# Four conditional residual layers on one core: copies of the low-rank factors moved off SyncE, a reordered start and a reordered hand-over

## The chip, the cores and the metric

The kernel runs on one core of a Trainium2 chip. The metric is the device time of the program in microseconds (us), the median of several runs; lower is better. A core has TensorE (PE in the rows, its weight loads PEld), VectorE (DVE), ScalarE (ACT), GpSimd (POOL) and SyncE (SP). SP computes nothing and only issues DMAs; ACT and POOL issue some too. Each engine takes its own instructions strictly in program order and waits for others on semaphores.

## The reference

`x` has 8 batches of 256 tokens of 1024 features, fp32. Four layers follow, each added to `x`:

```
x = x + x @ W0[id0[b]].T                                                       # L0, a weight picked for each batch
x = x + x @ W1.T + b1 + 2 * (x @ A1[id1[b]]) @ B1[id1[b]]                      # L1, shared weight, rank-16 part
x = x + x @ W2.T + b2 + coeff[b] * (x @ (2*mask[b] - 1))                       # L2, a mask for each batch
x = x + x @ W3.T + b3 + (x @ A3[id3[b]].T) @ B3[id3[b]].T                      # L3, as L1
```

## The kernel before

**Tiling.** The work is done in two groups of four batches (`GROUPS`), each group in two halves `j` of two batches (`PAIR`), so a matmul moves 256 columns (one batch) or 512 (a half). Activations are kept transposed, features on partitions. Every fp32 operand is split into two parts, `hi` (rounded by an ACT copy, line 497) and `lo` (the rest, a DVE subtraction, line 748 for weights), and each product is three matmuls: hi·hi, hi·lo, lo·hi (`three`, lines 1037 to 1039).

**Units.** A weight unit is 128 x 1024 fp32, 512 KB. An own layer (L0 and L2, `own_layer`) works through 32 units, two per output tile `t`, in each group: 24 matmuls of 256 columns a unit. In L0 the unit is a piece of the picked weight. In L2 it is a piece of the mask: ACT turns it into `coeff * (2*mask - 1)` (`sign`, line 528, with the scale and bias taken from `coeff_two` and `coeff_neg`), DVE adds the matching piece of `W2 + 1` (`merge`, line 793), ACT and DVE then split the sum. The pieces of W2 stand in two buffers, `aux`, which POOL refills from memory (`load_w2`, line 421): the load for tile `w` waits until the two units of tile `w-2` are merged. A shared layer (L1 and L3, `shared`) multiplies by one weight in seven block products instead of eight (`A11`, `A12`, `S1` to `S4`, `A22`); `T1` to `T4` are sums of input blocks. Group 0 computes the summed and split weights and POOL spills them (`spill`); group 1 loads them back (`kept_lo`, `kept_hi`).

**Rings.** Raw (later `lo`) weights have 7 slots, `hi` weights 4. SP loads unit `u` when unit `u-7` is done (`slot_free`, line 305). In group 1's shared layers SP issues, for each unit, the `lo` load and then the `hi` load, and the latter waits for unit `u-4`; the next `lo` load stands behind that wait.

**Low-rank part.** In tile `t = LORA_FROM = 10` of each own layer ACT and DVE split the picked factors of the next shared layer. The factor B then has to lie in `lora_b` in 8 groups of 16 partitions. `copy_lora` does that on SP (line 327): 8 DMAs of 64 KB, from `lora_h` to `lora_b`, behind each of the loads of units 28, 29, 30 and 31. Each shared layer's use of `lora_b` waits for all 32.

**Hand-over L1 to L2.** In the last products of L1, ACT and DVE finish the sums of L1 (`finish_sum`), split them as L2's input (`sum_hi`, `sum_lo`), and prepare L2's first units. The order is written out by hand at the end of `shared` on ACT and on DVE. In group 1 the first masks are loaded only after the `hi` load of the last product.

**Start.** ACT issues the 8 input tiles of half 1 (line 715), SP loads the ids, reads four of them (`rows_of`), loads units 0 and 1 and then the 8 tiles of half 0. ACT and DVE split 6 tiles, unit 0, 2 tiles, units 1 and 2.

**End.** POOL stores the results (`store`, line 439), the last one included.

## Time and profile before

| what | us |
|---|---|
| median of 3 runs | 790.29 (789.18 to 790.74) |
| profiled execution | 790.24 |
| its span, first to last instruction | 788.4 |
| PE busy in it | 733.4 (93%) |
| DVE busy | 515.8 |
| ACT busy | 415.0 |
| mean granted TensorE clock | 0.981 |

The profiled execution agrees with the median to 0.05 us. PE is the engine with the most work and is busy 93% of the span, but its ends are modelled; the rows below give its idle gaps and the length of each stage. The stages in time order are: start to 14.33; L0 to 116.07; L1 to 205.64; L2 to 310.50; L3 to 397.98 (group 0); L0 to 492.57; L1 to 580.14; L2 to 692.48; L3 to 780.12 (group 1); end 788.4.

### The profile page before, as it was taken

The page shows a single profiled execution, that of the slowest core. Times are in us where ns is not written, and L with a number is a line of the kernel's source. Part 1 is how long each engine was busy: PE and PEld are TensorE (multiplying, and loading weights), DVE is VectorE, ACT ScalarE, POOL GpSimd, SP SyncE. Part 2 cuts the span into 40 slices and gives each one's busy share as a digit, 9 for nine tenths or more (in the row PEclk, how much of TensorE's full clock was granted, in tenths as well). Part 3 has the DMA queues.
Part 4 walks back from the last instruction along what each step waited for, and adds up shares of the span by engine and source line. Part 5 has one row for each costly group of instructions (what it writes and reads, how often), then busy time and mean ns, then how long its engine had stood idle before and what let it go on. Part 6 is the DMA issues. An engine that isn't in the chain of part 4 may idle for free.

```text
span 788.4 us, 12090 instructions
## 1 busy us (share of the span) xinstructions
PE 733.4 (93%) x4800; PEld 675.4 (86%) x4800; DVE 515.8 (65%) x577; ACT 415.0 (53%) x504; POOL 83.7 (11%) x161
## 2 busy tenths in 40 slices
PE   2999979999899988999999998999988999699995
PEld 2999968788899977888899998888878999688884
DVE  3876549966799966993848674570379887547012
ACT  4655336454599955644335452432349897543210
POOL 1111002031010101131430000000000010001012
PEclk9999999999999998999999999999999999799998
DMA  8999789498578879879999567645546877864532
GB/s 316 344 320 325 222 261 399 169 351 289 176 239 313 279 175 315 345 269 392 372 393 334 188 174 202 266 148 180 205 164 196 296 257 207 243 214 161 213 134 106
DMA packets 63706, 200.12 MB, mean 254 GB/s; under 512 B 9106, under 2 KB 15250, under 8 KB 63650
## 3 DMA queue, kind: packets, MB, share of 16 engines
q1 hardware_dynamic: 43522, 130.05, 50.1%
q0 software_dynamic: 18976, 67.20, 23.3%
q10 hardware_dynamic: 1152, 2.10, 0.8%
q8 instruction: 38, 0.62, 0.3%
q14 instruction: 18, 0.15, 0.1%
HBM read 148.98 MB, written 41.94 MB: 242 GB/s over the span
## 4 chain that ended last, share of the span: by engine, by line
PE 55%; DVE 11%; DMA 11%; SPq 9%; ACT 8%; issue 6%; POOL 0%; POOLq 0%; ACTq 0%; DVEq 0%
PE bank L1037 17%; PE bank L1038 17%; PE bank L1039 17%; SPq L327 6%; ACT w_lo_f L528 4%; ACT w_hi L497 3%; DVE w_lo L748 3%; DMA kept_w<-aux 3%; PE bank L1097 3%; DVE w_lo_f L793 2%; DMA w_lo_f<-mask_dram 2%; DMA aux<-kept_w 2%; DMA w_lo_f<-w_dram 2%; PE bank L1104 1%; DMA aux<-w_dram 1%
## 5 line engine op out<-in xcount | busy, mean ns | idle before, releaser
L1037 PE MATMUL bank<-act,w_hi 128*128 128x256 f32 (+1 forms) x1472 | 471.9, 321 | 44.9 <-DVE w_lo L748 41.0
L1038 PE MATMUL bank<-act,w_hi 128*128 128x256 f32 (+1 forms) x1472 | 469.9, 319 | 0.0
L1039 PE MATMUL bank<-act,w_lo 128*128 128x256 f32 (+1 forms) x1472 | 469.3, 319 | 0.0
L1037 PEld LDWEIGHTS bank<-act,w_hi 128*128 128x128 f32 x1472 | 286.4, 195 | 63.9 <-DVE w_lo L748 27.3
L1039 PEld LDWEIGHTS bank<-act,w_lo 128*128 128x128 f32 x1472 | 286.1, 194 | 17.7
L1038 PEld LDWEIGHTS bank<-act,w_hi 128*128 128x128 f32 x1472 | 286.6, 195 | 15.9
L748 DVE TENSOR_TENSOR w_lo<-w_lo_f,w_hi 128x1024 fp32r<-128x1024 f32 x148 | 180.4, 1221 | 83.3 <-ACT w_hi L497 83.0
L497 ACT ACTIVATE w_hi<-w_lo_f 128x1024 fp32r<-128x1024 f32 x148 | 155.6, 1052 | 116.1 <-PE bank L1039 46.6
L793 DVE TENSOR_TENSOR w_lo_f<-w_lo_f,aux 128x1024 f32<-128x1024 f32 x64 | 78.1, 1221 | 58.4 <-ACT w_lo_f L528 54.7
L494 ACT ACTIVATE val<-bank,bias 128x512 f32<-128x512 f32 x96 | 64.1, 680 | 92.3 <-PE bank L1039 92.3
L497 ACT ACTIVATE act<-val 128x512 fp32r<-128x512 f32 x112 | 69.7, 627 | 49.3 <-DVE val L871 29.6
L528 ACT ACTIVATE w_lo_f<-w_lo_f,coeff_neg,coeff_two 128x1024 f32<-128x1024 int32 x64 | 78.8, 1231 | 29.0 <-DMA w_lo_f<-mask_dram 29.0
L871 DVE TENSOR_TENSOR val<-bank,val 128x512 f32<-128x512 f32 x64 | 41.7, 684 | 52.1 <-PE bank L1104 52.1
L497 ACT ACTIVATE act<-act_f 128x1024 fp32r<-128x1024 f32 (+1 forms) x48 | 42.7, 911 | 19.4 <-DVE act_f L856 13.5
L421 POOL DMA_DIRECT2D aux<-kept_w x32 | 16.9, 529 | 328.3 <-DVE w_lo_f L793 322.1
L812 DVE TENSOR_TENSOR act<-val,act 128x512 fp32r<-128x512 f32 x64 | 43.9, 686 | 11.9 <-ACT act L497 11.7
L861 DVE TENSOR_TENSOR act<-act_f,act 128x1024 fp32r<-128x1024 f32 x32 | 37.6, 1218 | 0.0
L439 POOL DMA_DIRECT2D out_dram<-val x32 | 17.3, 541 | 148.0 <-DVE val L871 146.9
L1097 PE MATMUL bank<-act,lora_a 128*32 128x256 f32 x256 | 29.7, 277 | 0.0
L1097 PEld LDWEIGHTS bank<-act,lora_a 128*32 128x32 f32 x256 | 27.6, 108 | 2.0
L411 POOL DMA_DIRECT2D kept_hi<-w_hi x28 | 14.9, 533 | 127.0 <-DVE w_lo L748 126.8
L834 DVE TENSOR_TENSOR act<-val,act 128x512 fp32r<-128x512 f32 x32 | 21.7, 687 | 7.9 <-ACT act L497 7.1
(38 smaller groups left out, 241.9 us busy)
## 6 DMA issues: line engine op xcount, KB each, us to landing
w_lo_f<-w_dram SPq DMA_DIRECT2D x92, 512.0 KB, 6.4
w_lo_f<-mask_dram SPq DMA_DIRECT2D x64, 512.0 KB, 4.6
aux<-kept_w POOLq DMA_DIRECT2D x32, 512.0 KB, 4.8
kept_hi<-w_hi POOLq DMA_DIRECT2D x28, 512.0 KB, 6.9
kept_lo<-w_lo POOLq DMA_DIRECT2D x28, 512.0 KB, 8.2
w_lo<-kept_lo SPq DMA_DIRECT2D x28, 512.0 KB, 4.7
w_hi<-kept_hi SPq DMA_DIRECT2D x28, 512.0 KB, 3.6
lora_b<-lora_h SPq DMA_DIRECT2D x128, 64.0 KB, 3.0
```

Source lines behind the costliest of these rows:

```text
L327: sp.dma_start(lora_b[at:at + RANK, b * D:(b + 1) * D].bitcast(F32), src).then_inc(lora_b_ready, 16)
L494: return nc.scalar.activation(dst, src, ACT.Identity, bias=b)
L497: return nc.scalar.activation(dst, src, ACT.Copy, scale=scale)
L528: nc.scalar.activation(raw_slot(u), raw_slot(u).bitcast(I32), ACT.Identity, scale=coeff_two[:, at:at + 1], bias=coeff_neg[:, at:at + 1]).t ...
L748: tt(lo_slot(u), src, hi_slot(u).bitcast(F32), ALU.subtract).then_inc(split_ready, 1)
L793: tt(raw_slot(u), raw_slot(u), aux_slot(w % AUX), ALU.add).then_inc(merged, 1)
L812: tt(part(s, o % HT, 1), by_batch(val_tile(o, j)), part(s, o % HT, 0).bitcast(F32), ALU.subtract).then_inc(own_split, 1)
L871: tt(v, (b if (half, j) in ((1, 1), (1, 2)) else a)[m][:, :], v, ALU.add).then_inc(sum_done, 1)
L1037: nc.tensor.matmul(dst, lhs_hi, moving_hi, start=start, stop=False, skip_group_check=more)
L1038: nc.tensor.matmul(dst, lhs_hi, moving_lo, start=False, stop=False, skip_group_check=more)
L1039: return nc.tensor.matmul(dst, lhs_lo, moving_hi, start=False, stop=stop, skip_group_check=more)
L1097: last = nc.tensor.matmul(dst[0:ROWS, b * TOKENS:(b + 1) * TOKENS], a, part(s, k % HT, h)[:, b, :], start=(k == 0 and h == 0), stop=(k == ...
```

## The change

Eight edits, all in one kernel:

1. **Start.** The input of half 1 is loaded by batch: for batch 0 four tiles from ACT's queue and four from SP's, for batch 1 all eight from POOL's, ahead of the constants. Unit 0 is loaded, split and waited for in two halves. The tiles of half 0 are loaded after unit 5, not after unit 1. Only one id is read before unit 0.
2. **Copies of the low-rank factor.** They leave SP. POOL writes `lora_h` (512 KB) to memory once (`keep_lora`) and, when that has landed, copies it back in 8 DMAs of 256 KB, each to 16 partitions (`copy_lora`).
3. **`hi` loads of group 1** are issued three units later than their `lo` loads, so SP isn't held by them.
4. **Sign.** ACT makes `2*mask - 1` with constants; DVE's merge becomes one `scalar_tensor_tensor` that multiplies by the coefficient and adds W2.
5. **Hand-over L1 to L2.** The order on ACT and DVE is written out anew: signs and merges stand earlier and between the sums.
6. **`LORA_ORDER`.** PE adds the low-rank products of block (1, 2) before `S4`, and those of (2, 2) after its first product rather than its second.
7. **Layer 3's end** on ACT and DVE: the same instructions in a slightly different order.
8. **End.** The last four stores are issued by SP.

```diff
@@ sync: start
             sp.dma_start(ids_sb[:, :], ids).then_inc(ids_loaded, 16)
+            for k in range(HT, KT):
+                sp.dma_start(first_tile(k, 0), x[KT + k, :, 0:TOKENS]).then_inc(first_loaded[0][k], 16)
             sp.wait_ge(ids_loaded, 16)
+            first_row = row_of(0, 0, w0.shape[0] // OT, PAIR)
+            first_unit = pick(w0, first_row * OT)
+            sp.dma_start(raw_slot(0)[:, 0:UNIT // 2], first_unit[:, 0:UNIT // 2]).then_inc(part_loaded, 16)
+            sp.dma_start(raw_slot(0)[:, UNIT // 2:UNIT], first_unit[:, UNIT // 2:UNIT]).then_inc(raw_loaded[0], 16)
...
-                    if i == 1 and g == 0:
+                    if i == RAW - 2 and g == 0:
                         for o in range(OT):
-                            sp.dma_start(val_tile(o, 0), x[o, :, :]).then_inc(x_loaded[tile_at(0, o)], 16)
+                            sp.dma_start(val_tile(o, 0), x[o, :, :]).then_inc(x_loaded[o], 16)
...
-                    if i >= OWN - QUAD:
-                        copy_lora(g, 1, i - (OWN - QUAD))
                 for i in range(PRODUCTS):
                     load_shared(g, 1, i, w1)
+                    if g and i >= RAW - HI:
+                        load_shared_hi(g, 1, i - (RAW - HI))
                 for i in range(OWN):
                     load_mask(g, i)
+                    if g and i < RAW - HI:
+                        load_shared_hi(g, 1, PRODUCTS - (RAW - HI) + i)
...
+            for m in M_ORDER:
+                o = HT * (half - 1) + m
+                sp.wait_ge(sum_done, sum_at(GROUPS - 1, 3, (half, j), m))
+                sp.dma_start(out[((GROUPS - 1) * HALVES + j - 1) * OT + o, :, :], val_tile(o, j - 1)).then_inc(
+                    last_stored, 16)
@@ gpsimd
+            def keep_lora(g, layer):
+                pool.wait_ge(lora_b_split, shared_layer(g, layer) + 1)
+                pool.dma_start(kept_b[:, :], lora_h[:, :].bitcast(F32)).then_inc(lora_b_kept, 16)
+
+            def copy_lora(g, layer):
+                pool.wait_ge(lora_b_kept, 16 * (shared_layer(g, layer) + 1))
+                for q in range(2 * COPIES):
+                    h = q // COPIES
+                    src = kept_b[h * QUAD * RANK:(h + 1) * QUAD * RANK, :].rearrange("(b r) n -> r b n", b=QUAD)
+                    dst = lora_b[q * RANK:(q + 1) * RANK, :].bitcast(F32).rearrange("r (b n) -> r b n", b=QUAD)
+                    pool.dma_start(dst, src).then_inc(lora_b_ready, 16)
+
+            def masked_weights(g, first):
+                for w in range(first, TILES):
+                    load_w2(g, w)
+                    if w == TILES - 3:
+                        keep_lora(g, 3)
+                    if w == TILES - 2:
+                        copy_lora(g, 3)
...
+            for k in range(KT):
+                pool.dma_start(first_tile(k, 1), x[KT + k, :, TOKENS:N]).then_inc(first_loaded[1][k], 16)
             pool.dma_start(one[:, :], eye).then_inc(consts_loaded, 16)
...
+            keep_lora(0, 1)
+            copy_lora(0, 1)
             for i in range(PRODUCTS):
...
-            for w in range(TILES):
-                load_w2(1, w)
-            for c in FINISHED:
+            keep_lora(1, 1)
+            copy_lora(1, 1)
+            masked_weights(1, 0)
+            for c in FINISHED[:3]:
@@ scalar: sign, and the end of shared in layer 1
-                nc.scalar.activation(raw_slot(u), raw_slot(u).bitcast(I32), ACT.Identity,
-                                     scale=coeff_two[:, at:at + 1],
-                                     bias=coeff_neg[:, at:at + 1]).then_inc(sign_ready, 1)
+                nc.scalar.activation(raw_slot(u), raw_slot(u).bitcast(I32), ACT.Copy,
+                                     scale=2.0, bias=-1.0).then_inc(sign_ready, 1)
...
                     begin_sum(g, layer, "S3", m)
+                    if n == 2 and layer == 1:
+                        sign(g, 0)
                 next_weights(g, layer, 10)
+                sign(g, 1)
+                sum_hi(g, HT)
+                sum_hi(g, HT + 1)
+                sign(g, 2)
...
@@ vector: merge, and the end of shared in layer 1
-                tt(raw_slot(u), raw_slot(u), aux_slot(w % AUX), ALU.add).then_inc(merged, 1)
+                nc.vector.scalar_tensor_tensor(
+                    raw_slot(u), raw_slot(u), coeff_sb[:, batch:batch + 1],
+                    aux_slot(w % AUX), ALU.mult, ALU.add).then_inc(merged, 1)
...
+                merge(g, 0)
+                merge(g, 1)
+                finish_sum(g, layer, HT)
+                finish_sum(g, layer, HT + 1)
+                sum_lo(g, HT)
...
+                sum_lo(g, 2 * HT + 3)
+                merge(g, 4)
+                finish_sum(g, layer, 3 * HT)
+                next_weights(g, layer, 13)
+                finish_sum(g, layer, 3 * HT + 1)
...
@@ tensor: shared
                 for m in M_ORDER:
                     begun("S1", m)
+                    low_rank_out(m, 1, b[m])
+                for m in M_ORDER:
                     product(g, layer, "S4", m, b[m], (2, 2), False, True)
-                    if m == 3:
+                    if m == M_ORDER[0]:
                         for later in M_ORDER:
                             begun("S3", later)
                             low_rank_out(HT + later, 1, a[later])
-                for m in M_ORDER:
-                    low_rank_out(m, 1, b[m])
```

## Rows read from the trace of the kernel before

**Rows 1.** The page of the whole span.

```profile
span 788.4 us, 12090 instructions
```

**Rows 2.** The timeline of PE (start, us busy, what, idle before and releaser).

```profile
109.75 0.58 PE L1037 MATMUL bank<-act,w_hi 128*128 128x256 f32 x1 [2.69 <-DVE w_lo L748]
...
216.68 0.39 PE L1037 MATMUL bank<-act,w_hi 128*128 128x256 f32 x1 [2.24 <-DVE w_lo L748]
...
291.39 0.36 PE L1037 MATMUL bank<-act,w_hi 128*128 128x256 f32 x1 [2.45 <-DVE w_lo L748]
...
492.57 0.47 PE L1037 MATMUL bank<-act,w_hi 128*128 128x512 f32 x1 [2.28 <-DVE act L812]
...
594.07 0.39 PE L1037 MATMUL bank<-act,w_hi 128*128 128x256 f32 x1 [4.00 <-DVE w_lo L748]
```

**Rows 3.** The busy time in windows (each busy time with x instructions, then PEclk).

```profile
14.33:17.63 3.30, 3.30 (x15) 3.30 (x16) 2.29 (x3) 0.68 (x1) 0.00 (x0) 1.00 1.07 392
...
14.33:116.07 101.74, 96.09 (x769) 95.33 (x769) 65.78 (x83) 48.27 (x59) 8.47 (x16) 0.98 0.90 297
...
109.79:113.20 3.41, 3.41 (x16) 3.41 (x17) 0.07 (x1) 0.00 (x0) 0.00 (x0) 0.50 0.90 278
...
116.07:205.64 89.57, 87.79 (x432) 73.75 (x433) 72.17 (x83) 47.19 (x60) 16.34 (x31) 1.00 0.77 287
...
205.64:310.50 104.86, 95.56 (x770) 94.80 (x769) 87.78 (x89) 86.04 (x97) 9.06 (x18) 0.97 0.79 253
...
310.50:397.98 87.48, 87.48 (x435) 73.76 (x434) 66.62 (x78) 42.33 (x56) 26.28 (x50) 1.00 0.93 347
...
397.98:492.57 94.59, 92.31 (x770) 92.14 (x769) 60.24 (x69) 42.96 (x51) 4.57 (x9) 1.00 0.80 255
...
580.14:692.48 112.34, 98.96 (x770) 98.03 (x769) 86.24 (x87) 83.18 (x95) 6.86 (x13) 0.94 0.74 236
```

**Rows 4.** The timeline of SP's queue, end of the first masked layer.

```profile
276.80 4.98 SPq L327 DMA_DIRECT2D lora_b<-lora_h  x8
```

**Rows 5.** The source view of L327, its DMA issues, ns min/median/max.

```profile
L327 SPq DMA_DIRECT2D lora_b<-lora_h x128: 507/589/2886, 83.1 to 680.2; - x128
```

**Rows 6.** The timeline of all engines, 0 to 16 us.

```profile
0.75 3.95 ACTq L715 DMA_DIRECT2D val<-x_dram  x8
...
4.67 1.29 SPq L305 DMA_DIRECT2D w_lo_f<-w_dram  x2
...
13.05 1.23 DVE L748 TENSOR_TENSOR w_lo<-w_lo_f,w_hi 128x1024 fp32r<-128x1024 f32 x1 [2.40 <-ACT w_hi L497]
```

**Rows 7.** DMA view of 18:28 us, then of 664:671 us.

```profile
DMA packets 1116, 4.09 MB, mean 409 GB/s; under 512 B 116, under 2 KB 116, under 8 KB 1116
...
DMA packets 555, 1.46 MB, mean 209 GB/s; under 512 B 201, under 2 KB 201, under 8 KB 554
```

**Rows 8.** The timelines of ACT and DVE, start of the second masked layer.

```profile
561.76 1.25 ACT L528 ACTIVATE w_lo_f<-w_lo_f,coeff_neg,coeff_two 128x1024 f32<-128x1024 int32 x1 [5.47 <-DMA w_lo_f<-mask_dram]
...
592.78 1.23 DVE L748 TENSOR_TENSOR w_lo<-w_lo_f,w_hi 128x1024 fp32r<-128x1024 f32 x1 [0.25 <-ACT w_hi L497]
```

**Rows 9.** The page, costliest groups of instructions.

```profile
L497 ACT ACTIVATE w_hi<-w_lo_f 128x1024 fp32r<-128x1024 f32 x148 | 155.6, 1052 | 116.1 <-PE bank L1039 46.6
...
L528 ACT ACTIVATE w_lo_f<-w_lo_f,coeff_neg,coeff_two 128x1024 f32<-128x1024 int32 x64 | 78.8, 1231 | 29.0 <-DMA w_lo_f<-mask_dram 29.0
```

**Rows 10.** The source view of L881.

```profile
L881 DVE SCALAR_TENSOR_TENSOR lora_h<-lora_b_f,lora_h x4: 1218/1219/1220, 81.8 to 657.2; 64x1024 fp32r<-64x1024 f32 x4
```

**Rows 11.** The source view of L425, landing of its DMAs.

```profile
DMA to landing us min/median/max: 4.1/6.5/11.5
```

**Rows 12.** The source view of L142, the end of the block.

```profile
L142 POOLq DRAIN  x1: 7089/7089/7089, 781.1 to 781.1; - x1
```

**Rows 13.** The source view of L439, landing of its DMAs.

```profile
DMA to landing us min/median/max: 2.3/4.1/12.2
```

More of the change, by code:

```diff
@@ L402, in _ @@
                     load_next(g, AT["S3", 0], 2, 0)
+                else:
+                    for i in range(PRODUCTS - (RAW - HI), PRODUCTS):
+                        load_shared_hi(g, 3, i)
+            half, j = FINISHED[3]
+            for m in M_ORDER:
[3 more added lines that the diff above has]
+                    last_stored, 16)
+            sp.wait_ge(last_stored, 16 * HT)
             for t in range(TILES):
-                sp.wait_ge(stored[t], 16 * GROUPS)
+                last = t in [tile_at(0, HT + m) for m in M_ORDER]
+                sp.wait_ge(stored[t], 16 * (GROUPS - 1 if last else GROUPS))
         @block.gpsimd
@@ L466, in _ @@
                 spill(1, i)
-            for w in range(AUX, TILES):
-                load_w2(0, w)
+            masked_weights(0, AUX)
             after = {AT["S1", 0]: (1, 1), AT["S4", 1]: (2, 2), AT["A22", 1]: (1, 2)}
@@ L689, in shared @@
                         next_weights(g, layer, 9)
+                    if n == 2 and layer == 1:
+                        sign(g, 0)
                 next_weights(g, layer, 10)
-                if layer == 1:
-                    sign(g, 0)
-                    for n in range(HT, 2 * HT):
-                        sum_hi(g, n)
                 if next_group:
@@ L697, in shared @@
                         next_hi(t)
-                next_weights(g, layer, 11)
-                if layer == 1:
-                    sign(g, 1)
-                    for n in range(2 * HT, 3 * HT):
-                        sum_hi(g, n)
-                    sign(g, 2)
+                if layer == 3:
+                    for i in range(11, PRODUCTS):
+                        next_weights(g, layer, i)
+                    return
+                sign(g, 1)
+                sum_hi(g, HT)
+                sum_hi(g, HT + 1)
@@ L708, in shared @@
                 next_weights(g, layer, 13)
-                if layer == 1:
-                    sign(g, 4)
-                    for n in range(3 * HT + 1, 4 * HT):
-                        sum_hi(g, n)
-            for t in range(OT):
-                act_e.dma_start(val_tile(t, 1), x[KT + t, :, :]).then_inc(x_loaded[t], 16)
+                for n in range(3 * HT + 1, 4 * HT):
+                    sum_hi(g, n)
+            for k in range(HT):
+                act_e.dma_start(first_tile(k, 0), x[KT + k, :, 0:TOKENS]).then_inc(first_loaded[0][k], 16)
@@ L725, in _ @@
+            act_e.wait_ge(raw_loaded[0], 16)
+            copy(hi_slot(0)[:, UNIT // 2:UNIT], raw_slot(0)[:, UNIT // 2:UNIT]).then_inc(hi_ready, 1)
+            for k in range(HT):
+                first_part_hi(k, 1)
+            own_weight(0, 1)
+            for k in range(HT, KT):
+                first_part_hi(k, 1)
+            own_weight(0, 2)
             act_e.wait_ge(consts_loaded, 5 * 16)
-            copy(coeff_two[:, :], coeff_sb[:, :], 2.0).then_inc(coeff_ready, 1)
-            copy(coeff_neg[:, :], coeff_sb[:, :], -1.0).then_inc(coeff_ready, 1)
@@ L867, in finish_sum @@
                 a, b = bank_sets(layer)
-                dve.wait_ge(lora_added, 4 * HT * shared_layer(g, layer) + n + 1)
+                dve.wait_ge(lora_added, 4 * HT * shared_layer(g, layer) + LORA_ORDER.index((half, j)) * HT + n % HT + 1)
+                if (half, j) == (1, 2):
+                    i = AT["S4", m // 2]
+                    if m % 2:
+                        dve.wait_ge(units_done, unit(g, layer, i) + 1)
+                    else:
+                        dve.wait_ge(half_done, PRODUCTS * shared_layer(g, layer) + i + 1)
                 dve.wait_ge(sum_begun, begun_at(g, layer, (half, j), m))
@@ L938, in next_weights @@
                     own_weight(g + 1, 0, n - PRODUCTS)
-            def finish_and_split(g, layer, first, last):
-                for n in range(first, last):
-                    finish_sum(g, layer, n)
-                    if layer == 1 and n > first:
-                        sum_lo(g, n - 1)
             def shared(g, layer):
@@ L1023, in _ @@
-            for i in range(1, HI - 1):
-                own_weight(0, 0, i)
+                finish_sum(g, layer, 3 * HT + 1)
+                sum_lo(g, 3 * HT)
+                finish_sum(g, layer, 3 * HT + 2)
+                sum_lo(g, 3 * HT + 1)
+                finish_sum(g, layer, 3 * HT + 3)
+                sum_lo(g, 3 * HT + 2)
+                sum_lo(g, 3 * HT + 3)
+            nc.vector.memset(warm[:, 0:1], 0.0).then_inc(warm_ready, 1)
+            for k in range(KT):
+                first_part_lo(k, 0)
@@ L1025, in _ @@
+            for k in range(HT, KT):
+                first_part_lo(k, 1)
+            own_weight(0, 0, 2)
             dve.wait_ge(consts_loaded, 5 * 16)
```

181 lines of the change are left out of this document (104 added, 77 removed).

## The prediction

> **What bounds the kernel now.** I read the page first: the span is 788.4 us [rows 1], and PE is busy nearly all of it. So each microsecond to be won is a PE gap or a stretch of PE at half clock. The timeline of PE shows 16 gaps, 46.7 us in all; five of them stand in [rows 2], the largest being the 14.33 us before the first matmul [rows 3]. Then the windows by stage [rows 3]. Stages without a gap give the floor: L3 of group 0 has PE busy for all of its 87.48, and L0 of group 1 takes 94.59 with a single gap of 2.28 [rows 2, 3], so an own layer without a stall is about 92.2 and a unit 92.2 / 32 = 2.88. Against these floors the other stages lose:
> - L0, group 0: 101.74 − 92.2 = 9.5. Its first 3.30 us hold 15 matmuls, 0.22 each, against 2.88 / 24 = 0.12 later [rows 3]: half rate, 1.5 lost. Unit 2 comes 0.7 late. The remaining 7.3 are its last three units, with the 2.69 gap at 109.75 and 3.4 us at granted clock 0.50, the 1.2 GHz level, behind it [rows 2, 3].
> - L1, group 0: 89.57 − 87.48 = 2.1.
> - L2, group 0: 104.86 − 92.2 = 12.7, of which 2.5 lie at its start (gap 2.24 at 216.68) and 10.2 in its last five units, the first of them the gap at 291.39 [rows 2, 3].
> - L0, group 1: 2.4, at its last unit.
> - L2, group 1: 112.34 − 92.2 = 20.1, of which 6.9 are its first units (the 4.00 gap at 594.07 and slow clock behind it), 1.2 the middle, 12.0 the last five units.
>
> After gaps of 2.69 and more PE fell to 0.50, after those of 2.45, 2.28 and 2.24 it did not [rows 2, 3]; I charge a gap of over 2.6 us with 1.7 more (3.4 us at half).
>
> **The copies on SP (edit 2), removed.** In the last four units of every own layer SP issues 8 DMAs behind each load. One issue takes 0.589, eight take 4.98 [rows 4, 5], while PE needs a unit each 2.88. The loads fall behind by 2.1 us a unit until the 7 slots of lead are used up; DVE's split of the late weight then ends PE's wait [rows 2]. With the copies gone SP's queue has only a load in each 2.88. So 7.3 + 10.2 + 2.4 + 12.0 = 31.9 us lose their cause. L1's 2.1 of group 0 follows from the same: DVE prepares the first shared weights about 3 us later than it could and arrives 1.78 late at the low-rank product. I take 2.0 of it.
>
> **What edit 2 adds.** The same bytes go through POOL's queue and memory: one write of 0.52 MB, then 8 copies of 0.26 MB, 2.1 MB. In L0 nothing that is soon needed stands behind them on POOL: the spills of the shared units or, in group 1, W2 loads for more than 90 us later. In L2 the load of the W2 piece for tile 15 stands behind the copies. That is a new wait. Call L the start of L2. The factors are split in tile 10, at about L + 66 (tile 10 is over at L + 63.4, and ACT and DVE have the low-rank instructions besides). POOL's write lands 6.5 later, the median of the like writes (4.1 to 11.5) [rows 11], so the copies' data starts near L + 74. Ahead of the end of the tile-15 load lie 2.1 MB of copies, 0.52 of its own, and some 4 masks or weights of SP's, 2.1. Large tiles move at 409 GB/s; the stretch with the copies at 209 [rows 7]. All 4.7 MB at 409 take 11.5, at 209 22.5. The old copies read from and wrote to few partitions, the new read from memory, so for the 2.1 MB I take 300, between the two, and 409 for the rest: 7 + 6.4 = 13.4, landing at L + 87.4. DVE then merges unit 30 and only after it splits unit 29, which its program has behind: 2 x 1.2 = 2.4, L + 89.8. PE wants unit 29 at L + 29 x 2.88 = L + 83.5. A wait of 6.3 and 1.7 of slow clock: 8.0 in each L2. By the bounds it is 11.5 → 4.4 + 1.7 = 6.1, and 22.5 → 15.4 + 1.7 = 17.1; a fast landing of the write (4.1) would bring the lower end to about 2. Instead of 10.2 and 12.0 L2's end loses 8.0 and 8.0: a gain of 6.2, not 22.2. The two L0 ends keep their 9.7.
>
> The trace has 64 KB copies to 16 partitions landing at 209 GB/s with the masks among them [rows 7]. The Trainium skill (SBUF — State Buffer, section Door 1) says that DMA bandwidth depends on how many of 16 ports the partitions reach; by its map 16 neighbouring partitions reach four, an estimate from its 436 GB/s of 109. That speaks against the new copies, and the case by it is the second rival below; the measured 209 is above it, but it mixes wide tiles with the copies.
>
> **Start (edit 1).** Before: ACT issues for 3.95, the first weight is issued at 4.67 behind four ids, and waits for 2.1 MB of input in the same engines; its split ends at 14.28 [rows 6]. After: batch 0 (1.05 MB) and batch 1 come in parallel queues, the first half unit (0.26 MB) is issued near 4.2 after one id. The bytes that must come first are batch 0, most of batch 1 and that half, 2.1 MB instead of 2.6, and the split is of half a unit. Before, the 2.6 MB were there at 12.0 (DVE's 13.05 less ACT's 1.05 [rows 6, 9]). At that pace 2.1 MB are there 1.3 earlier, 10.7; at the 392 GB/s of [rows 3] from about 2.2 they need 5.4, 7.6. ACT and DVE on half a unit (0.6 and 0.7) put PE at 8.9 to 12.0; I take 10.0, a little on the fast side since nothing small stands ahead of batch 0 any more. Units 0 and 1 then take 4.4 (slow clock as before) and 2.9, unit 2 starts at 17.3 in place of 22.31. But the input of half 0 now comes ahead of unit 6: 8.9 MB with a W2 piece, at 400 GB/s from about 5, land near 27, with 2.4 for its split 29.5, against 28.8 wanted: 0.7 returned. Gain 22.3 − 17.3 − 0.7 = 4.3 (2.3 to 5.4).
>
> The Trainium skill (DMA: Bandwidth & Descriptors, section Issuing engines are not separate DMA queues) says that DMAs of several engines run on the same 16 DMA engines and save only time on the sequencers. By it the three queues win none of the transfer; 1 to 2 us from fewer ids and shorter issues, and the sum would be some 2 us longer.
>
> **Hand-over (edits 3, 5, 6, and 4).** In group 1 ACT's first sign waits 5.47 for the mask until 561.76 [rows 8], since SP issues it behind the last `hi` load. From there the chain of ACT and DVE is all but closed until DVE starts unit 3's split at 592.78 [rows 8], and PE's gaps follow. Edit 3 has the mask three products (3 x 24 matmuls of 0.227 = 16 us) earlier, edits 5 and 6 start the signs and merges in ACT's and DVE's idle time during S3 and S4, and the first sums 2.7 earlier (one product of 12 matmuls). DVE has after S3 five merges, 12 sums, 12 splits of 512 columns and three weight splits: 8 x 1.15 + 24 x 0.6 = 23.6 of work up to unit 2, from 184 on: ready near 206, wanted at L + 5.76 = 211.4; unit 3 at 212 against 214.3. So no gap: 2.5 + 6.9 = 9.4 gained (bounds 4 to 9.4: if only the late mask is mended, group 1 becomes like group 0). Edit 4: the new merge has two tensors and a scalar, as L881 has over 64 partitions, 1.22 as the plain one [rows 10]; ACT's sign now 1.23 would be between 1.05, a plain copy, and 1.23 [rows 9]. PE hides both: in group 0 it has no gap between units 3 and 27 (from 216.68 to 291.39) [rows 2]. Without that cover 0.18 x 64 = 11.5 would be its most. Value 0. Edit 7: the same instructions, and L3 of group 0 has no gap; 0, to 1 lost.
>
> **End (edit 8).** POOL's final DRAIN begins at 781.1 with its last store and takes 7.09 [rows 12], until 788.2. That store lands 2.3 after its issue [rows 13], at 783.4. With POOL's last store near 770.9 its drain ends before 778 and what remains is SP's landing and the closing barrier, 783.4 + 0.8 = 784.2. Gain 4.2 (0 if the drain is set by something else).
>
> **Sum.** 4.3 + 7.3 + 2.0 + 2.4 + 6.2 + 9.4 + 4.2 = 35.8. 790.24 − 35.8 = 754.4, on the profiled execution's own time, which is within 0.05 of the median.
>
> **Rivals.**
> - *The tile-15 load is no wait.* Writes land in 4.1 and copies are fast, so PE never sees them. For it: in a stretch of large tiles 409 GB/s [rows 7]. Against: copies are narrow. Then 16 us more are won: 738.5.
> - *Narrow copies.* At about 109 GB/s, 2.1 MB take 19.2; landing at L + 99.6, 18.5 late at unit 29 with 1.7: 20.2 in place of 8.0, twice: 779. For it: the 209 of [rows 7] hold wide masks too. Half way (150 GB/s) would be 765.
> - *The hand-over stays DVE-bound.* ACT and DVE pass blocks back and forth and the new order only moves the gap: 9.4 not won, 763.8. For it: ACT is busy 86.0 and DVE 87.8 of the 104.9 of group 0's L2 [rows 3], so there is little slack.
> - *Slower than before.* One mechanism: POOL's round trip at the end of L2 holds PE so long that it eats all else. It would have to lose 8 + 35.8 / 2 = 26 in each L2, which needs the copies below about 80 GB/s. Nothing in the trace moves so slowly except single stragglers.
> - *The change does nothing* would need the copies not to be the cause; the 8 issues between two loads at each of the four places speak against it.
>
> **Chances.** The forecast, L2's end losing 5 to 11 each and the rest as above, 748 to 761: 0.46. First rival 0.20, second with its half way 0.15, third 0.14, slower 0.03, no change 0.02. The range from 739 to 767 takes in the first rival and the third and leaves out the slow copies. 0.2% is about what a measurement of this kernel can tell; faster 0.95, same 0.02, slower 0.03.
>
> **What would show it.** PE's first matmul near 10 us; no PE gap in the last three units of L0 in both groups, and stages near 92.2 there; L1 of group 0 at 87.5; no gap before unit 3 of L2; in both L2 a gap before unit 29 whose chain goes DVE, DMA of W2, POOL, and under it the copies' landing rate; POOL's DRAIN ending before SP's last landing. Wrong would be: gaps elsewhere in L2, a gap over 2 us at unit 6 of the start, or a merge of over 1.3.

## The result, and the profile after

The changed kernel takes 808.07 us (804.60 to 808.80, 4 runs), the kernel before on the same chip 789.75: 1.022 times as long, 95% interval 1.019 to 1.025. I had forecast 754.4 with a range from 739 to 767 and had given slower a chance of 3 in 100. One of e1's four executions below fell in a slower state of the chip (838.34) and is left out: its median is 825.01, with it 827.05. The page of the changed kernel begins with its span, which stands against [rows 1]:

```profile
span 807.0 us, 12029 instructions
```

Its stages by the windows view (columns as in [rows 3]: length, then busy time of PE, PEld, DVE, ACT, POOL, then PEclk, DMA share, GB/s). In order: L0, L1, L2 of group 0, L0, L1, L2 of group 1.

```profile
11.53:108.17 96.64, 95.17 (x768) 94.97 (x769) 70.41 (x93) 51.20 (x68) 15.20 (x30) 1.00 0.95 314
108.17:205.68 97.51, 89.58 (x435) 75.08 (x434) 71.23 (x81) 47.63 (x61) 14.81 (x28) 0.96 0.84 284
205.68:321.69 116.01, 95.44 (x771) 95.04 (x769) 86.57 (x86) 79.16 (x95) 13.07 (x25) 0.91 0.79 236
...
409.16:511.40 102.24, 92.57 (x770) 92.19 (x769) 66.95 (x75) 47.15 (x55) 8.36 (x17) 0.97 0.84 259
511.40:601.10 89.70, 89.70 (x432) 75.36 (x433) 40.98 (x49) 32.71 (x45) 1.06 (x2) 0.97 0.50 172
601.10:716.21 115.11, 95.19 (x771) 94.72 (x769) 81.11 (x80) 76.39 (x91) 10.93 (x21) 0.91 0.80 237
```

L0 of group 0 is 5.1 shorter than in [rows 3], L1 behind it 7.9 longer, both L2 longer (11.2 and 2.8), L0 of group 1 7.6 longer. PE's busy time hardly moved (732.8 against 733.4), so the loss is waiting. Behind its start PE has eight gaps, 59.6 us in all; the rows show the start and the five longest, 54.9 us (start, us busy, what, and in brackets the idle time before and its releaser):

```profile
11.53 0.58 PE L1135 MATMUL bank<-act,w_hi 128*128 128x256 f32 x1 [11.53 <-DVE w_lo L1112]
...
139.90 0.58 PE L1207 MATMUL bank<-lora_h,lora_b 128*128 128x256 f32 x1 [7.93 <-DVE lora_h L968]
...
286.98 0.39 PE L1135 MATMUL bank<-act,w_hi 128*128 128x256 f32 x1 [3.39 <-DVE w_lo L809]
...
311.67 0.58 PE L1135 MATMUL bank<-act,w_hi 128*128 128x256 f32 x1 [17.18 <-DVE w_lo L809]
...
511.40 0.77 PE L1135 MATMUL bank<-act,w_hi 128*128 128x512 f32 x1 [7.84 <-DMA w_hi<-kept_hi]
...
705.08 0.58 PE L1135 MATMUL bank<-act,w_hi 128*128 128x256 f32 x1 [18.52 <-DVE w_lo L809]
```

Of the gaps of before [rows 2] only the one at the start of L1 of group 1 has a successor in its place (511.40, with another releaser). Four of the new ones are 7.8 to 18.5 long; those of [rows 2] were 2.2 to 4.0. What PE waits for at 311.67 is read from DVE's timeline: its merge had waited 19.33 for a piece of W2.

```profile
309.19 1.28 DVE L856 SCALAR_TENSOR_TENSOR w_lo_f<-w_lo_f,coeff_sb,aux 128x1024 f32<-128x1024 f32 x1 [19.33 <-DMA aux<-kept_w]
```

POOL's timeline says who stood ahead of that piece: the write of the factors at 275.01, the eight copies at 282.55, and at 286.57 the load for tile 15, which landed at 309.1, 22.5 after its issue.

```profile
264.96 0.53 POOL L448 DMA_DIRECT2D aux<-kept_w  x1 [4.73 <-DVE w_lo_f L856]
275.01 0.54 POOL L452 DMA_DIRECT2D kept_b<-lora_h  x1 [9.52 <-DVE lora_h L958]
275.54 0.53 POOL L448 DMA_DIRECT2D aux<-kept_w  x1
282.55 4.02 POOL L461 DMA_DIRECT2D lora_b<-kept_b  x8 [6.48 <-DMA kept_b<-lora_h]
286.57 0.55 POOL L448 DMA_DIRECT2D aux<-kept_w  x1
```

The same rows hold a second wait, which isn't one for the copies. The write of the factors kept POOL waiting 9.52 for DVE's split of them, and the W2 load for tile 14 stands behind it. Such loads had come each 5.3 us; this one is issued 10.6 after the last, at 275.54. DVE waits for it, and from this comes PE's gap at 286.98, with 3.42 us at granted clock 0.55 behind it:

```profile
284.51 1.28 DVE L856 SCALAR_TENSOR_TENSOR w_lo_f<-w_lo_f,coeff_sb,aux 128x1024 f32<-128x1024 f32 x1 [5.60 <-DMA aux<-kept_w]
```

The source views of the copies (L461) and of SP's loads of weights and masks (L320), issue to landing, and the DMA view of 289:303, the middle of the copies:

```profile
DMA to landing us min/median/max: 4.7/13.5/23.1
...
DMA to landing us min/median/max: 3.1/5.4/23.5
...
DMA packets 602, 2.05 MB, mean 147 GB/s; under 512 B 105, under 2 KB 105, under 8 KB 600
q0 software_dynamic: 470, 1.56, 86.2%
q1 hardware_dynamic: 130, 0.47, 16.8%
```

The two queues together hold all 16 DMA engines for the whole time (86 and 17%), yet move 147 GB/s. [rows 7] has 409 in a stretch of wide tiles. The engines are not short of work; a packet takes 2.6 times as long on the mean (43 packets a us against 112). SP's queue (q1) gets 0.47 MB in 14 us, one weight, while PE takes one each 2.88.

In L1 of group 0 the same copies act through ACT. Its timeline ahead of the gap at 139.90:

```profile
125.96 1.06 ACT L549 ACTIVATE w_hi<-aux 128x1024 fp32r<-128x1024 f32 x1 [8.00 <-DMA kept_hi<-w_hi]
126.92 2.41 ACT L546 ACTIVATE val<-bank,bias 128x512 f32<-128x512 f32 x4
131.21 1.06 ACT L549 ACTIVATE w_hi<-aux 128x1024 fp32r<-128x1024 f32 x1 [1.88 <-DMA kept_hi<-w_hi]
132.17 2.37 ACT L549 ACTIVATE lora_h<-bank 32x512 fp32r<-32x512 f32 x4
```

ACT may overwrite a `hi` slot only once its spill has landed, and the spills stand on POOL's queue behind the copies: the last copy landed at 123.50, the first spill, issued at 102.41, at 125.86. So ACT's part of the split for the low-rank product (`lora_h`), next in its program, starts at 132.17, DVE's part ends at 139.85, and PE waits for it.

### The profile page after: what moved, and what is told of

It reads as the page before. It is cut to its first block, busy times and chain, and to the rows that moved or that the text cites. A ratio compares the mean times of both kernels' runs of the same rounds, so it can differ in the third digit from the quotient of the medians.

```text
span 807.0 us, 12029 instructions
## 1 busy us (share of the span) xinstructions
PE 732.8 (91%) x4800; PEld 674.7 (84%) x4800; DVE 518.8 (64%) x586; ACT 404.2 (50%) x511; POOL 104.6 (13%) x201
## 4 chain that ended last, share of the span: by engine, by line
PE 62%; DMA 22%; DVE 9%; SPq 3%; issue 3%; POOL 1%; ACT 0%; DVEq 0%
PE bank L1135 19%; PE bank L1136 19%; PE bank L1137 19%; DMA aux<-kept_w 8%; DMA w_lo_f<-w_dram 4%; DMA kept_w<-aux 4%; DVE w_lo L809 3%; DVE w_lo_f L856 3%; PE bank L1200 3%; DMA w_hi<-kept_hi 2%; PE bank L1207 2%; DMA kept_b<-lora_h 1%; DMA w_lo_f<-mask_dram 1%; DMA aux<-w_dram 1%; POOL lora_b L461 1%
## 5 line engine op out<-in xcount | busy, mean ns | idle before, releaser
L549 ACT ACTIVATE w_hi<-w_lo_f 128x1024 fp32r<-128x1024 f32 (+1 forms) x149 | 155.3, 1047 | 139.2 <-DVE w_lo_f L856 51.2
L856 DVE SCALAR_TENSOR_TENSOR w_lo_f<-w_lo_f,coeff_sb,aux 128x1024 f32<-128x1024 f32 x64 | 82.0, 1282 | 76.6 <-DMA aux<-kept_w 50.1
L549 ACT ACTIVATE act<-val 128x512 fp32r<-128x512 f32 (+1 forms) x120 | 70.7, 599 | 65.2 <-DVE val L871 35.7
L578 ACT ACTIVATE w_lo_f<-w_lo_f 128x1024 f32<-128x1024 int32 x64 | 67.1, 1049 | 11.8 <-DMA w_lo_f<-mask_dram 11.5
L877 DVE TENSOR_TENSOR act<-val,act 128x512 fp32r<-128x512 f32 x64 | 43.9, 687 | 11.3 <-ACT act L549 11.3
L487 POOL DMA_DIRECT2D out_dram<-val x28 | 15.2, 545 | 144.7 <-DVE val L948 144.1
L1207 PEld LDWEIGHTS bank<-lora_h,lora_b 128*128 128x128 f32 x128 | 20.5, 193 | 11.1 <-DVE lora_h L968 8.4
```

Source lines behind the costliest of these rows:

```text
L549: return nc.scalar.activation(dst, src, ACT.Copy, scale=scale)
L578: nc.scalar.activation(raw_slot(u), raw_slot(u).bitcast(I32), ACT.Copy, scale=2.0, bias=-1.0).then_inc(sign_ready, 1)
L856: nc.vector.scalar_tensor_tensor(raw_slot(u), raw_slot(u), coeff_sb[:, batch:batch + 1], aux_slot(w % AUX), ALU.mult, ALU.add).then_inc(me ...
L877: tt(part(s, o % HT, 1), by_batch(val_tile(o, j)), part(s, o % HT, 0).bitcast(F32), ALU.subtract).then_inc(own_split, 1)
```

## The experiments

Three theories at the start. **1**: the copies write few partitions at a time; they are slow by that, and hold all other traffic. **2**: memory is the slow part, by the round trip, or because the engines all read the same 256 KB, just written. **Order**: the copies do little harm; only the tile-15 load behind them on POOL's queue is late. All times in us; "before" was run beside each set and had 785.97 to 788.86. Differences between runs are of medians, and the sets ran on different chips: by the ratios they come out up to 7 us smaller or 2 larger (e8 gains 44 for 51, e2 23 for 27, edit 2 costs 27 and 34 for 31 and 32).

| run | copies | us | ratio to before (95%) |
|---|---|---|---|
| changed kernel | 8 x 256 KB from memory, 16 partitions | 808.07 | 1.022 (1.019 to 1.025) |
| e1 | 8 x 256 KB, 64 partitions, source four times 16 rows | 825.01 | 1.047 (1.040 to 1.055) |
| e2 | as changed, behind tile 15's load | 781.13 | 0.993 (0.991 to 0.996) |
| e3 | edit 2 undone | 777.45 | 0.988 (0.983 to 0.993) |
| e4 | before + edit 2 | 819.26 | 1.043 (1.037 to 1.049) |
| e5 | 16 partitions, four regions of memory | 809.18 | 1.029 (1.025 to 1.033) |
| e6 | as e1, the four from four regions of memory | 829.92 | 1.056 (1.052 to 1.060) |
| e7 | 32 x 64 KB from `lora_h`, groups in turn | 750.77 | 0.955 (0.951 to 0.958) |
| e8 | 4 x 512 KB from memory, 128 partitions | 757.24 | 0.967 (0.960 to 0.973) |
| e9 | as e7, one group four times | 775.80 | 0.987 (0.982 to 0.992) |
| e10 | as e7, from memory | 760.68 | 0.970 (0.964 to 0.976) |
| e11 | before + copies of e7 | 762.44 | 0.970 (0.965 to 0.975) |
| e12 | as e7, halves in turn | 751.91 | 0.951 (0.942 to 0.960) |
| e13 | e12, `hi` loads first | 743.24 | 0.942 (0.935 to 0.949) |
| e14 | 8 x 256 KB, 64 partitions, rows one to one | 780.93 | 0.990 (0.984 to 0.996) |

**Is it edit 2 (e3, e4)?** e3 is the changed kernel with `copy_lora` back on SP, e4 the kernel before with `keep_lora`, `copy_lora` and `masked_weights` of the change.

> The changed kernel with edit 2 undone alone: 32 copies of 64 KB issued by SP as before, all other edits kept. Theory 1: edit 2 is the whole of the loss and the others gain what the trace shows of them, 2.3 at the start, 9.4 at the hand-over, 5.1 at the end: 790.2 - 16.8 = 773.4. Rival (the others gain less once L2's late units are as before, since the start of L2 then hits the same wall): 778 to 788.

> The kernel before with edit 2 alone (POOL writes the factors to memory and reads them back in 8 copies to 16 partitions). Theory 1: edit 2 costs about 35 us whatever the other edits do: 790.2 + 34.7 = 825 (815 to 830). Rival (the loss comes from edit 2 together with the new order of the loads or of ACT and DVE): 790 to 808.

Measured 777.45 and 819.26. Edit 2 costs 31 us on top of the other seven edits and 32 on top of none: it is the whole of the loss and more. The seven others gain 10 of the 16.8 that I expected.

**Order on POOL (e2).**

```diff
                     if w == TILES - 3:
                         keep_lora(g, 3)
-                    if w == TILES - 2:
-                        copy_lora(g, 3)
+                copy_lora(g, 3)
```

> The changed kernel, only POOL's order in L2 changed: the W2 load for tile 15 is issued ahead of the eight copies. Theory 1 (the slow copies hold every queue): the gap before unit 29 shrinks, but the copies then lie beside the shared weights of L3 as they do in group 0's L1, with latencies of 15 to 22 us there, so the time moves from L2's end to L3's start; 780 to 808. Theory 2 (what costs is only that the tile-15 load stands behind the copies in POOL's queue): both gaps of 17 to 18 us and their half clock (8.5 each) go, about 51 less: 757.

Measured 781.13, at the low end of theory 1 and far from the 757 of the order theory. The gaps before unit 29 are gone; the copies still land 5.1/13.9/24.3 (min/median/max) after issue and SP's weights of L3 13 to 20 after theirs, and PE now waits at L3's start:

```profile
690.18 0.77 PE L1134 MATMUL bank<-act,w_hi 128*128 128x512 f32 x1 [8.94 <-DMA w_hi<-kept_hi]
```

So 27 us of the loss need the tile-15 load behind the copies. The copies are as slow as before, and their delay moved to loads with more slack. Whether the loss also goes when the copies are quick and the order stays is e8's question.

**Destination or memory, first try (e1, e5, e6).** e1 makes each copy 64 partitions wide; e5 has the four copies of a half read four regions; e6 does both.

```diff
@@ e1
-                for q in range(2 * COPIES):
-                    h = q // COPIES
+                for q in range(2 * QUAD):
+                    h, b = q // QUAD, q % QUAD
+                    at = h * QUAD * RANK + b * RANK
...
-                    src = kept_b[h * QUAD * RANK:(h + 1) * QUAD * RANK, :].rearrange("(b r) n -> r b n", b=QUAD)
+                    src = kept_b[at:at + RANK, :].unsqueeze(0).broadcast_to((COPIES, RANK, D))
-                    dst = lora_b[q * RANK:(q + 1) * RANK, :]...
+                    dst = lora_b[h * P // 2:(h + 1) * P // 2, b * D:(b + 1) * D].bitcast(F32)
@@ e5
+                    src = kept_b[q % COPIES, h * QUAD * RANK:(h + 1) * QUAD * RANK, :].rearrange(...)
```

> The changed kernel with the same 8 copies of 256 KB from the same memory, at the same places in POOL's queue, but each copy writes 64 partitions of 4 KB (one batch) in place of 16 partitions of 16 KB (all batches). Theory 1 (few partitions at the destination make the copies slow, and everything else in the DMA engines stands behind them): copies land 0.6 to 1.2 us apart instead of 2.3 to 3.7, SP's loads beside them in 5 to 8 us instead of 14 to 22, the tile-15 piece of W2 in under 10 instead of 22.5; the gaps of 7.9 (L1, group 0), 7.8 (L0, group 1), 17.2 and 18.5 (L2) with the half clock behind them go: 740 to 752 us. Theory 2 (the round trip through memory, or reading the same rows of memory four times, is what costs): no difference, 800 to 810.

> The changed kernel, its 8 copies narrow as they are (16 partitions of 16 KB), but each of the four copies of a half reads a region of memory of its own: POOL writes the factors to memory four times at the first low-rank layer (1.6 MB more there) and once at the other three, where three of four copies then bring older factors (so the low-rank part is wrong from the second shared layer on, the bytes are the same). Widening alone changed nothing (the copies still landed 1.2 to 9 us apart). Theory 2a (all DMA engines read the same 256 KB of memory at once, and that place of memory serves them slowly): 4 KB packets of the copies fall from 500 ns to 160 to 250, copies land about 0.7 to 1.5 apart, 745 to 765 us. Theory 1 again (16 partitions too few, and the wide form slow for another reason): packets stay at 400 to 500 ns, 795 to 812.

> As the kernel before it in this set, and with each copy writing 64 partitions of 4 KB: both suspects taken away. Theory 2a: 740 to 760, the copies 0.65 us apart (256 KB at 400 GB/s). If narrow destination and shared source each limit: only this one of the four combinations is fast, 740 to 755, and the one with narrow copies stays near 800. If neither is the cause (it is what POOL's queue does with copies from memory): this too stays at 800 or above.

Measured 825.01, 809.18 and 829.92. Reading the same place of memory is ruled out: with regions of their own the copies are as slow. Theory 1 seemed to fall too, since wider copies were slower still: two theories down and none left. What was wrong was the test. A copy to 64 partitions still writes one half of them only, and I had changed the shape of what it reads as well.

**Destination or memory, second try (e7 to e10, e14).** e7 has no memory: POOL copies from `lora_h`, behind the tile-15 load.

```diff
...
+                for b in range(QUAD):
+                    for h in range(2):
+                        at = h * QUAD * RANK + b * RANK
+                        for c in range(COPIES):
+                            to = (h * COPIES + c) * RANK
+                            pool.dma_start(lora_b[to:to + RANK, b * D:(b + 1) * D].bitcast(F32),
+                                           lora_h[at:at + RANK, :].bitcast(F32)).then_inc(lora_b_ready, 16)
```

> The version with the tile-15 W2 load ahead of the copies (781 us), and now the copies go on POOL's queue straight from lora_h to lora_b, 32 of 64 KB, without memory; SP issues none. Theory 2a (the shared place in memory): they land at the pace of issue, about 0.6 us apart, and SP's loads beside them in 3 to 6 us; L1 of group 0 loses its gap of 7.5: 748 to 762. Theory 1 (16 partitions at the destination): 2.1 MB hold everything as before, 775 to 790.

Measured 750.77: better than both kernels. By itself this speaks for memory as the culprit, for these copies too write 16 partitions. So from here one thing at a time: e10 has e7's 32 copies in e7's order, read from memory (`kept_b[at:at + RANK, :]`); e9 has e7's copies in another order (h, c, then b innermost, so that four go to the same 16 partitions on end); e8 is the changed kernel with four copies of all 128 rows to all 128 partitions (`lora_b[:, b * D:(b + 1) * D] <- kept_b[:, :]`): as many bytes, but most parts then lie where they don't belong, so it is for timing only, like e14 below.

> The changed kernel; in place of 8 copies of 256 KB to 16 partitions there are 4 of 512 KB, each the whole of what POOL wrote, to all 128 partitions (the parts land in partitions where they don't belong, so the low-rank part is wrong; the bytes, the memory and the place in the queue are the same). The 64-partition form may have been no fair test of the destination: its copies still write half of the partitions, and within one of them neighbours go at the same time. Theory 1 (what the destination takes at a time is the limit): 4 KB packets at 160 to 220 ns instead of 500, the four land 1.3 to 2.5 apart, tile 15's W2 in under 12 us, 742 to 758. Theory 2b (memory just written, read again through POOL's queue, is slow whatever the destination): packets stay at 400 to 500, 800 to 812.

> The direct version (750.8: 32 copies of 64 KB from lora_h, behind the tile-15 load), only their order changed: the four batches of one group of 16 partitions one after another, in place of neighbouring groups in turn. Theory 1 in its strict form (copies in flight at once must not share the 16 partitions): SP's loads beside the copies go from 9 to 15 us of latency to 15 to 20, all DMA engines together fall from 300 GB/s to below 200, gaps come back, 760 to 775. Theory 1b (a single packet for each engine and copy leaves the other queues their turn, whatever the order): 749 to 753.

> The direct version, but each of the 32 copies of 64 KB reads the factors from memory, where POOL wrote them before, instead of from lora_h. Against the version with the same order of POOL and 8 copies of 256 KB (781) only the size of a copy differs. Theory 1 and 1b (destination, and four packets on end for each engine): 749 to 756, about the direct version with 3 to 5 us more before the copies begin. Theory 2b (reading back from memory is slow): 778 to 785.

Measured 757.24, 775.80 and 760.68. e9 differs from e7 by the order of the same instructions alone and loses 25 us. e8 has copies from the same memory at the same place of the queue and gains 51 over the changed kernel; they differ in what they write and also in number (4 of 512 KB) and in the order of the rows that they read. e10 reads memory and is 10 from e7, 20 from e2; it lies between its two ranges, and e9 just above its own. e2 has e9's order of partitions, from memory and with four times larger copies, and is 5 from it. So the order is worth 20 to 25 us and the way through memory 5 to 10, of the 20 some part perhaps by size. The source views, issue to landing of the copies, in the order e7, e9, e10, e8:

```profile
DMA to landing us min/median/max: 2.8/6.4/10.6
```

```profile
DMA to landing us min/median/max: 2.6/9.7/17.6
```

```profile
DMA to landing us min/median/max: 3.0/7.5/12.6
```

```profile
DMA to landing us min/median/max: 4.9/7.3/11.1
```

And the DMA view while copies are under way, e7 (279:290) and e9 (280:297) with SP's queue, q1, and e8 (272:284):

```profile
DMA packets 997, 2.89 MB, mean 263 GB/s; under 512 B 292, under 2 KB 292, under 8 KB 997
q1 hardware_dynamic: 494, 1.83, 64.7%
```

```profile
DMA packets 1185, 3.37 MB, mean 198 GB/s; under 512 B 368, under 2 KB 368, under 8 KB 1182
q1 hardware_dynamic: 565, 2.08, 63.4%
```

```profile
DMA packets 1155, 4.20 MB, mean 350 GB/s; under 512 B 133, under 2 KB 133, under 8 KB 1153
```

From 198 to 263 GB/s for all queues together is the order alone (e9, e7). The ends, 147 in the changed kernel and 350 in e8, differ in width, order and size of the copies at once, and width by itself doesn't do it: e1's copies write 64 partitions each, and its view of 300:312 has 142, that of e14 (below), of the same width, 253 (269:281). e10's small ones in turn have 245 (280:292). The copies themselves aren't quicker in e7: in L2 of group 0 its 2.1 MB took from 266.32 to 290.38, 87 GB/s, the changed kernel's from 282.55 to 307.03, 86. What differs is what gets through beside them: SP's queue moved 1.83 MB in 11 us in e7 (166 GB/s), 2.08 in 17 in e9 (122), 0.47 in 14 in the changed kernel (34). e9's new gaps stand where theory 1 has them, at the low-rank product and at the next shared layer:

```profile
135.74 0.58 PE L1197 MATMUL bank<-lora_h,lora_b 128*128 128x256 f32 x1 [5.52 <-DVE lora_h L958]
...
679.26 0.77 PE L1125 MATMUL bank<-act,w_hi 128*128 128x512 f32 x1 [8.51 <-DMA w_hi<-kept_hi]
```

Theory 1 stands, in this form: copies to the same small set of partitions shouldn't follow each other on the queue; they hold up all other traffic. The Trainium skill (SBUF — State Buffer, section Door 1) gives the map: 16 neighbouring partitions reach four of 16 ports, at most about 109 GB/s; the groups 0 and 1 reach different ones, 0 and 2 the same. Where copies stay in one group the traces are below that figure: 79 to 86 GB/s in the changed kernel's four places, 65 to 70 in e9's, from first issue to last landing. They don't show the ports as the cause: e7's copies, issued one each 0.48 (135 GB/s), took as long in all as the changed kernel's, and e12 below, whose order reaches four sets of ports in turn by the map, gained nothing over e7. The Trainium skill (DMA: Bandwidth & Descriptors, section Back-pressure in remote DMA) says of transfers between cores that stalled writes stall the other queues of the same DMA engine; SP's loads within one core fit that (14.3 to 14.9 from issue to landing in the view above), but no run shows the mechanism.

e14 takes the disputed wide form again, with memory rows one to one:

```diff
...
+                for h in range(2):
+                    for b in range(QUAD):
+                        pool.dma_start(lora_b[h * P // 2:(h + 1) * P // 2, b * D:(b + 1) * D].bitcast(F32),
+                                       kept_b[h * P // 2:(h + 1) * P // 2, :]).then_inc(lora_b_ready, 16)
```

> The version with four full copies (757.2), each now cut into its two halves of 64 partitions, rows of memory one to one (the parts again lie in wrong partitions). The 64-partition copies that took 827 and 830 read four times 16 rows; if 64 partitions in itself is slow, this too is above 800; if it was the split of those copies over the engines or the order of their rows, this stays at 755 to 768.

Measured 780.93, in neither range: between e8's 757 (128 partitions) and the changed kernel's 808 (16), as a half would be, its copies landing 3.6/8.5/16.5 after issue. So e1's further 44 us belong to the source: blocks of 16 rows, four to a copy, where e14 reads 64 rows one to one. It isn't that rows are read again, for e6 reads each from a region of its own and has 829.92. By what mechanism is open. The Trainium skill (DMA: Bandwidth & Descriptors, section Why a DMA increments its semaphore by 16 and not by 1) says that a DMA is spread over the largest number of engines, up to 16, that divides the outermost size of both its sides. For e1 and e6 that would be four, for e14 16; no view here shows the engines one by one.

**What the other edits are worth, and a better order (e11 to e13).** e11 is the kernel before with e7's copies. e12 is e7 with c ahead of h in the loops. e13 is e12 with

```diff
-                    load_shared(g, 1, i, w1)
                     if g and i >= RAW - HI:
                         load_shared_hi(g, 1, i - (RAW - HI))
+                    load_shared(g, 1, i, w1)
```

and the same in layer 3 and behind `load_mask`.

> The kernel before with the direct copies on POOL alone (in L0 ahead of the spills, in L2 behind the tile-15 load); none of the other seven edits. With copies that harm nobody, the other edits are worth what my prediction gave them, 2.3 at the start (as the trace has it), 9.4 at the hand-over, 5.1 at the end: 750.8 + 16.8 = 767.6 (764 to 771). If they are worth as little as against the copies on SP (787.4 - 777.5 = 10): 760.8.

> The direct version (750.8) with a third order of the same 32 copies: lower and upper half of the partitions in turn (groups 0, 4, 1, 5, 2, 6, 3, 7), where the direct version went 0, 1, 2, 3 and then 4 to 7, and the 775.8 version stayed four copies long in one group. Theory 1 (copies in flight together must not write the same part of the partitions; by the Trainium skill, SBUF — State Buffer, section Door 1, neighbouring groups of 16 and the two halves reach four different sets of ports): one step better than 750.8, SP's loads beside the copies in 5 to 10 us instead of 9 to 15, 743 to 749. Rival (the direct version's order is already enough, what remains is the sum of bytes): 749.5 to 752.

> As the run before it, and in group 1's shared layers SP issues each hi load ahead of the lo load that is released at the same unit (edit 3 had it behind). In all versions with edit 3 PE waits 2.8 to 9 us for the first hi weight of L1 and L3 of group 1; with edit 3 undone (the before kernel with direct copies) there is no such gap. Theory: the 512 KB of lo ahead of it cost 1.3 to 3 us in each of the two: 2 to 6 us less than the run before it. Rival (the gap is the sum of all traffic there, the order of two loads is nothing): within 1 us.

Measured 762.44, 751.91 and 743.24. With copies that do little harm the seven other edits gain 11.7 (e11 to e7), not 16.8. By PE's timelines they gain 3.6 at the start, 6.0 in the two L2 and 9.1 at the end, and lose 7.2 at the borders of group 1's shared layers. That is edit 3: e7 waits there for a `hi` weight issued behind a `lo` weight that is due three units later, and has gaps of 2.76 and 5.00. With the two loads swapped the longer one shrinks from 4.42 to 1.70 (e12, then e13), the shorter, 1.79, goes, and the kernel gains 8.7 (e12 to e13, same chip), more than the 2 to 6 expected; all of it lies in group 1's four layers, 1.7 to 2.6 in each:

```profile
656.14 0.77 PE L1125 MATMUL bank<-act,w_hi 128*128 128x512 f32 x1 [4.42 <-DMA w_hi<-kept_hi]
```

```profile
649.84 0.47 PE L1125 MATMUL bank<-act,w_hi 128*128 128x512 f32 x1 [1.70 <-DMA w_hi<-kept_hi]
```

e12 missed: spreading over the halves as well brings nothing over e7. e13 is the fastest of all, 5.8% under the kernel before.

## Why the prediction was wrong

The forecast's own time, less the 1.8 around the span, is a span of 752.6; the trace has 807.0, 54.4 more. By its steps:

- **Rate of the copies: the step that failed.** "The old copies read from and wrote to few partitions, the new read from memory, so for the 2.1 MB I take 300." They went at 86 and 79 in the two L2. Where they read was taken as what sets the rate; the runs show that it is where they write and in what order (e9 against e7 by order alone, e8 against the changed kernel), and that the way through memory costs little (e10). The tile-15 load landed at L + 103.4, not L + 87.4, of which 2.9 is that the copies began at L + 76.9, not L + 74; the wait was 17.2 and 18.5 where I had 6.3. L2: 116.0 and 115.1 against a forecast of 100.2 and 101.4, 29.5 together. The order of events at the end was right: PE, DVE's merge, W2, POOL's copies. With copies that move, in e8, the tile-15 load lands at L + 87.9 and L + 87.6, L2 takes 99.4 and 100.4, and the kernel takes 757.24 against the 754.4 forecast. (e7's copies go at 87 too, but nothing that is soon needed stands behind them in L2, and SP's queue gets through beside them.) The old copies couldn't have shown the rate either: SP issued 64 KB each 0.589 in the median [rows 5], 111 GB/s.
- **A wait left out.** POOL stands at the write of the factors until DVE has split them, with tile 14's load behind it. The 29.5 hold its gaps too: 3.39 and the slow clock behind it in group 0, 1.41 in group 1 (680.43); e8 has 3.46 and 2.75 there.
- **"In L0 nothing that is soon needed stands behind them on POOL": false.** Spills stand there, and ACT needs them landed to reuse `hi` slots. And slow copies delay SP's queue too, which the sentence did not ask about: in group 1 the first `hi` weight of L1, issued at 493.25, landed at 511.15. Price: L1 of group 0 9.9, L0 of group 1 10.0, the half clock behind it in L1 2.1.
- **The hold on SP (edit 2's gain): right.** The gap at 109.75 [rows 2] is gone. L0 of group 0 ends 7.9 earlier than before, by the start and this. e8 has L0 of group 1 at 92.35 and both L1 at 87.47, near the floors of [rows 3].
- **Hand-over: right.** The first four units of L2, in the windows view, hold PE for all of their time in both groups, where [rows 2] had 2.24 and 4.00:

```profile
205.68:217.20 11.52, 11.52 (x99) 11.52 (x98) 10.86 (x13) 8.46 (x12) 0.53 (x1) 1.00 0.52 177
...
601.10:612.62 11.52, 11.52 (x98) 11.52 (x97) 11.07 (x13) 9.96 (x13) 0.53 (x1) 1.00 0.63 203
```

- **Edit 3 valued as a pure gain: wrong**; it costs some 7 us around the two borders (e11 to e7; 8.7 come back in e13). In the changed kernel this can't be told from what the copies cost there.
- **Start: mis-sized.** PE began at 11.53, not 10.0; unit 2 at 20.06, not 17.3; no wait at unit 6. With a gap of 1.5 at unit 21 L0 of group 0 ends 3.7 later than forecast. The prediction's sentence on the Trainium skill had 1 to 2 us for this edit, and 2.3 were won up to unit 2 (22.31 to 20.06).
- **Edit 4: right.** DVE's merge takes 1.28 against 1.22, ACT's sign 1.05 against 1.23 [rows 9]; in e7 PE has no gap inside either L2, so it hides both.
- **End: right.** Span less PE's last end is 3.2, before 8.3; 5.1 for 4.2.

The stages add up: 29.5 + 9.9 + 10.0 + 2.1 + 3.7 − 0.9 = 54.3, the last the end.

The rival *narrow copies* had the mechanism and nearly the rate (109) and still came to 779, since it charged L2 alone. The rival *slower than before* needed "copies below about 80 GB/s" for the same reason: with 22 us lost at the L0 borders, 86 suffice. Its 3 in 100 came from that omission, and from holding 209 GB/s in [rows 7] against slow copies, though the prediction itself notes that wide masks were in the same stretch.

## What to carry to other kernels

Ask of a DMA how many partitions it writes, which one comes next on the queue, and how its source is cut, before asking how large it is: transfers that follow each other to the same 16 partitions hold up every queue (the changed kernel, e9), the same bytes going round the partitions did so far less (e7), and a source of four blocks cost another 44 us (e1 against e14). When work moves from one queue to another, list who is behind it there, spills that guard a buffer included, and who shares the DMA engines. When two loads are released by the same event, issue first the one that is due first (e13).

## What the runs showed of the hardware

POOL's final DRAIN is longer in the kernels in which POOL issues more DMAs, but not by their number alone: 6.76 after 161 (e3), 7.09 after 157 (before), 8.24 and 10.11 after 197 (e1, the changed kernel), 10.43 after 193 (e4), 11.08 after 285 and 289 (e11, e7). What sets it is open. The end-of-block rows of the changed kernel and of e11:

```profile
L144 POOLq DRAIN  x1: 10110/10110/10110, 793.0 to 793.0; - x1
```

```profile
L142 POOLq DRAIN  x1: 11084/11084/11084, 749.0 to 749.0; - x1
```

In the changed kernel it begins with POOL's last store, 793.0, and is over before SP's last store lands (2.0 after issue). In e11, where POOL issues the last store, it ends the kernel: 12.3 from PE's end to the span's end, 3.2 in e7. Edit 8 is thus worth 5 against the kernel before (8.3 to 3.2), and 9 with the copies on POOL (e4's 11.7 to 3.2, e11's 12.3 to 3.2).
